# Attention units reordered on three engines, two causal heads per score matmul, extra matmuls only in a layer's first units

### Which function is being tuned?

```python
# layers 1 and 3: 32 query heads of 8, 8 key heads, no mask
scores = jnp.einsum('bkgsd,bktd->bkgst', qh, kh) / sqrt(8)
weights = jax.nn.softmax(scores, axis=-1)
out = jnp.einsum('bkgst,bktd->bkgsd', weights, vh)
# layer 2: 16 query heads of 16, 4 key heads, rms norm and rope on q and k, causal
scores = jnp.einsum('bgnqd,bgkd->bgnqk', qg, k) * scale
scores = jnp.where(causal, scores, -1e30)
out = jnp.einsum('bgnqk,bgkd->bgnqd', softmax(scores), v)
out = out.reshape(...) @ w_out.T
# the whole
x = x + xattn_L(layernorm(x), ctx, ctx)
x = x + ffn_L(layernorm(x), ...)      # L = 0, 1, 2, 3
```

### What does the change do?

From iteration 4 of each layer on, no extra matmuls are issued (EXTRA = 0). In layers 1 and 3 the row transposes move to the start of an iteration, the turned maxima between the two halves of it, and ScalarE copies the summed values one iteration earlier, between its two exponentials; the ring's plan follows. GpSimd adds a group's result one step later and after the split of the maxima. In layer 2 the second score product of two heads that share a key block goes in one matmul of twice the columns.

```diff
@@ -45,6 +45,7 @@
 ST_BANK = 3
 OT_BANK = 7
 LAG = 4
+EXTRA = 0
 G_BANK, U_BANK, LOGIT_BANK = 4, 5, 7
 ROUTED = (12, 8, 32, 8)
 ROUTER_AT = (0, 12, 20, 52)
@@ -146,6 +147,12 @@
             g = (s - 7) // 2 if s % 2 else -1
         return g if 0 <= g < self.groups else None
 
+    def out_at(self, s):
+
+        if self.causal:
+            return self.group_at(s)
+        return (s - 6) // 2 if s % 2 == 0 and 0 <= (s - 6) // 2 < self.groups else None
+
     def late(self, n):
 
         first = (0, 2) if self.causal else (2, 5)
@@ -162,20 +169,36 @@
         if marked:
             self.marks[key] = len(self.marks) + 1
 
+    def take_max(self, s, pair):
+        if s < self.units:
+            for c in (2 * pair, 2 * pair + 1):
+                self.take(("max", s, c), "a_max", self.chunk0 + s * self.chunks + c + 1)
+
+    def take_step(self, s):
+        if self.step_at(s) is not None:
+            self.take(("mT", self.step_at(s)), "a_mT", self.step0 + self.step_at(s) + 1)
+
+    def take_rows(self, s):
+        for n in self.tb_at(s):
+            self.take(("tb", n), "qT_ready", self.tb0 + n + 1)
+
     def plan(self):
 
         for n in self.tb_at(-1):
             self.take(("tb", n), "qT_ready", self.tb0 + n + 1)
         for s in self.iterations():
-            if s < self.units:
-                for c in range(self.chunks):
-                    self.take(("max", s, c), "a_max", self.chunk0 + s * self.chunks + c + 1)
-            if self.step_at(s) is not None:
-                self.take(("mT", self.step_at(s)), "a_mT", self.step0 + self.step_at(s) + 1)
+            if not self.causal:
+                self.take_rows(s)
+            self.take_max(s, 0)
+            if not self.causal:
+                self.take_step(s)
+            self.take_max(s, 1)
+            if self.causal:
+                self.take_step(s)
             if self.group_at(s) is not None:
                 self.take(("sum", self.group_at(s)), "a_div", self.group0 + self.group_at(s) + 1)
-            for n in self.tb_at(s):
-                self.take(("tb", n), "qT_ready", self.tb0 + n + 1)
+            if self.causal:
+                self.take_rows(s)
             tail = s - self.units
             if self.L == 1 and tail == 0:
                 for i in (0, 1):
@@ -674,11 +697,11 @@
                                            .rearrange("p (i u d) -> p i u d", u=2, d=8), ALU.add
                                            ).then_inc(sem("a_done"), 1)
 
-                for n in range(hd.steps + 3):
-                    if not hd.causal and 0 <= n - 3 < hd.groups:
-                        add(n - 3)
+                for n in range(hd.steps + 4):
                     if n < hd.steps:
                         split_max(n)
+                    if not hd.causal and 0 <= n - 4 < hd.groups:
+                        add(n - 4)
                     for t in hd.late(n):
                         low(t)
 
@@ -985,11 +1008,10 @@
                     for r in (0, 1):
                         pe.matmul(banks[r][:, :, 0:P], identb[:, :], mask_k[:, 0:S], start=True, stop=False,
                                   skip_group_check=True)
-                    for i in (0, 1):
-                        for r in (0, 1):
-                            ins = pe.matmul(banks[r][:, i, :], kbuf[rows[r], k, b * S + tt * P:b * S + (tt + 1) * P],
-                                            qT[rows[r], b, 2 * k + i, tt * P:S], start=False, stop=i == 1,
-                                            skip_group_check=True)
+                    for r in (0, 1):
+                        ins = pe.matmul(banks[r], kbuf[rows[r], k, b * S + tt * P:b * S + (tt + 1) * P],
+                                        qT[rows[r], b, 2 * k:2 * k + 2, tt * P:S], start=False, stop=True,
+                                        skip_group_check=True)
                     ins.then_inc(sem(f"a_st{tt}"), 1)
 
                 def scores_in(U, half):
@@ -1049,21 +1071,27 @@
                     to_rows(n, 4 if n else 0)
                 for s in hd.iterations():
                     sU, vU = s - LAG, s - LAG - 1
-                    extra = 4 if not hd.causal or s < LAG else 2
+                    extra = 4 if s < LAG else EXTRA
+                    if not hd.causal:
+                        for n in hd.tb_at(s):
+                            to_rows(n, extra)
                     scores_in(sU, 0)
                     if s < hd.units:
                         queries_in(s)
                     maxima_in(s, 0)
                     values(vU, 0)
                     values(vU, 1)
+                    if not hd.causal and hd.step_at(s) is not None:
+                        turn_max(hd.step_at(s), extra)
                     scores_in(sU, 1)
                     maxima_in(s, 1)
-                    if hd.step_at(s) is not None:
+                    if hd.causal and hd.step_at(s) is not None:
                         turn_max(hd.step_at(s), 0 if hd.tb_at(s) else extra)
                     if hd.group_at(s) is not None:
                         turn_sums(hd.group_at(s))
-                    for n in hd.tb_at(s):
-                        to_rows(n, extra)
+                    if hd.causal:
+                        for n in hd.tb_at(s):
+                            to_rows(n, extra)
                     tail = s - hd.units
                     if L == 1 and tail == 0:
                         turn_keys()
@@ -1238,6 +1266,25 @@
                     act.wait_ge(sem("ring_full"), hd.full(("tb", n)))
                     act.copy(qf[:, n * 512:(n + 1) * 512], ps[:, hd.bank(("tb", n)), :]).then_inc(sem("qT_ready"), 1)
 
+                def sums_out(s):
+
+                    g = hd.out_at(s)
+                    if g is not None:
+                        done = g + 1 if hd.causal else 2 * g + 2
+                        act.wait_ge(sem("a_pv"), hd.unit0 + done)
+                        if g >= 2:
+                            act.wait_ge(sem("ring_full"), hd.full(("sum", g - 2)))
+                        act.copy(ot[:, g % 2, :], ps[:, OT_BANK, 0:S]).then_inc(sem("a_ot"), 1)
+
+                def max_out(s):
+
+                    n = hd.step_at(s)
+                    if n is not None:
+                        act.wait_ge(sem("ring_full"), hd.full(("mT", n)))
+                        if n >= 2:
+                            act.wait_ge(sem(hd.m_sem(n - 2)), 32 * hd.m_uses(n - 2))
+                        act.copy(mT[:, n % 2, :], ps[0:32, hd.bank(("mT", n)), 0:P]).then_inc(sem("a_mT"), 1)
+
                 for n in hd.tb_at(-1):
                     rows_out(n)
                 if L != 2:
@@ -1247,12 +1294,11 @@
                 for s in hd.iterations():
                     sU = s - LAG
                     tail = s - hd.units
-                    g = hd.group_at(s)
-                    if g is not None:
-                        act.wait_ge(sem("a_pv"), hd.unit0 + s - LAG - 1)
-                        if g >= 2:
-                            act.wait_ge(sem("ring_full"), hd.full(("sum", g - 2)))
-                        act.copy(ot[:, g % 2, :], ps[:, OT_BANK, 0:S]).then_inc(sem("a_ot"), 1)
+                    if hd.causal:
+                        sums_out(s)
+                    else:
+                        for n in hd.tb_at(s):
+                            rows_out(n)
                     for half in (0, 1):
                         if 0 <= sU < hd.units:
                             act.wait_ge(sem(f"a_st{half}"), hd.unit0 + sU + 1)
@@ -1262,14 +1308,13 @@
                             dst = e[:, sU % 2, half, 0:2 * w].rearrange("p (a b) -> p a b", a=2)
                             src = ps[:, ST_BANK + 2 * half:ST_BANK + 2 * half + 2, 0:w]
                             act.activation(dst, src, ACT.Exp, scale=hd.scale).then_inc(sem(f"a_e{half}"), 1)
-                    n = hd.step_at(s)
-                    if n is not None:
-                        act.wait_ge(sem("ring_full"), hd.full(("mT", n)))
-                        if n >= 2:
-                            act.wait_ge(sem(hd.m_sem(n - 2)), 32 * hd.m_uses(n - 2))
-                        act.copy(mT[:, n % 2, :], ps[0:32, hd.bank(("mT", n)), 0:P]).then_inc(sem("a_mT"), 1)
-                    for n in hd.tb_at(s):
-                        rows_out(n)
+                        if not hd.causal and half == 0:
+                            sums_out(s)
+                            max_out(s)
+                    if hd.causal:
+                        max_out(s)
+                        for n in hd.tb_at(s):
+                            rows_out(n)
                     for t in hd.high_at(s):
                         high(L, t)
                     if L == 2 and tail == 0:

```

### What did one profiled run look like?

The page is one execution under the profiler, slowest core; times in us unless marked ns, Lnnn a source line. Parts: engine busy times, 40 slices in busy tenths (PEclk is TensorE's granted clock), DMA queues, the critical chain, the costliest instruction groups (busy, mean ns, idle before and its releaser), DMA issues.

```text
span 1033.5 us, 15598 instructions
## 1 busy us (share of the span) xinstructions
PE 875.4 (85%) x5533; PEld 605.7 (59%) x5574; DVE 634.2 (61%) x1341; ACT 375.8 (36%) x596; POOL 272.4 (26%) x339
## 2 busy tenths in 40 slices
PE   5389968889869808888699999999998798896998
PEld 2367745445457604555677777777776444553665
DVE  7666576677754585344555555555555677777544
ACT  3122236666603322444132232322222276664000
POOL 6444201111143231002014444444441011113020
PEclk9999968999969958999689999999999699998799
DMA  7523100000321000000033535353430000002001
GB/s 199 117 74 107 56 1 3 4 4 3 81 57 31 11 0 1 3 2 33 1 97 114 145 109 140 107 140 107 140 107 21 1 3 3 4 3 65 20 1 41
DMA packets 21141, 55.70 MB, mean 54 GB/s; under 512 B 4434, under 2 KB 8618, under 8 KB 20774
## 3 DMA queue, kind: packets, MB, share of 16 engines
q1 hardware_dynamic: 21084, 54.94, 18.7%
HBM read 51.46 MB, written 2.90 MB: 53 GB/s over the span
## 4 chain that ended last, share of the span: by engine, by line
PE 73%; DVE 15%; issue 6%; ACT 3%; POOL 1%; DMA 1%; SPq 0%; ACTq 0%; DVEq 0%; POOLq 0%
PE ps L79 14%; PE ps L80 13%; PE ps L81 13%; PE ps L887 7%; PE ps L1024 6%; PE ps L970 4%; DVE mx L1555 3%; PE ps L925 2%; PE ps L903 2%; DVE bst L1326 2%; PE ps L739 1%; PE ps L1120 1%; PE ps L944 1%; DVE root L1341 1%; PE ps L990 1%
## 5 line engine op out<-in xcount | busy, mean ns | idle before, releaser
L1555 DVE TENSOR_REDUCE mx<-ps 128x2 f32<-128x512 f32 (+1 forms) x320 | 196.5, 659 | 113.3 <-PE ps L925 68.7
L1264 ACT ACTIVATE e<-ps 128x1024 f32<-128x1024 f32 (+1 forms) x160 | 156.2, 983 | 56.1 <-PE ps L970 36.0
L79 PE MATMUL ps<-zhl,wh 128*128 128x512 f32 x352 | 144.4, 410 | 0.0
L628 POOL TENSOR_TENSOR wh<-raw,one 128x768 fp32r<-128x768 f32 (+1 forms) x48 | 69.2, 1441 | 276.0 <-PE ps L81 255.7
L80 PE MATMUL ps<-zhl,wh 128*128 128x512 f32 x352 | 141.2, 401 | 0.0
L81 PE MATMUL ps<-zhl,wl 128*128 128x512 f32 x352 | 140.8, 400 | 0.0
L1220 ACT CAST qT<-e 128x512 fp32r<-128x512 f32 x96 | 59.5, 620 | 207.9 <-DVE e L1495 195.4
L1502 DVE TENSOR_TENSOR qT<-e,qT 128x512 fp32r<-128x512 f32 x96 | 86.5, 901 | 65.9 <-ACT qT L1220 64.5
L1483 DVE TENSOR_TENSOR e<-e,ps 128x512 f32<-128x512 f32 x80 | 55.0, 688 | 78.9 <-PE ps L81 78.9
L631 POOL TENSOR_TENSOR wl<-raw,wh 128x768 fp32r<-128x768 f32 (+1 forms) x48 | 97.9, 2039 | 3.8
L887 PE MATMUL ps<-mask_k,identb 128*128 128x512 bf16 x253 | 75.9, 416 | 26.1 <-DVE mx L1555 19.4
(11 more groups left out here) (187 smaller groups left out, 1309.9 us busy)
## 6 DMA issues: line engine op xcount, KB each, us to landing
qT<-wsc SPq DMA_DIRECT2D x38, 512.0 KB, 4.1
raw<-in_experts SPq DMA_DIRECT2D x40, 384.0 KB, 4.4
kbuf<-kst SPq DMA_DIRECT2D x8, 832.0 KB
raw<-in_experts SPq DMA_DIRECT2D x8, 256.0 KB, 3.4
raw<-in_experts SPq DMA_DIRECT2D x4, 512.0 KB, 3.7
kbuf<-kst SPq DMA_DIRECT2D x2, 800.0 KB
qT<-mT SPq DMA_DIRECT2D x80, 8.0 KB
x<-in_x SPq DMA_DIRECT2D x2, 512.0 KB, 4.7
```

The source lines that it names most:

```text
L79: pe.matmul(out, Lh, Rh, start=start and first, stop=False, skip_group_check=True)
L628: pool.tensor_tensor(wh[:, eb, 0:cols], raw[:, eb, 0:cols], one[:, :].broadcast_to([P, cols]), ALU.mult).then_inc(sem(f"f{L}_hi{eb}"), 1)
L1264: act.activation(dst, src, ACT.Exp, scale=hd.scale).then_inc(sem(f"a_e{half}"), 1)
L1555: dve.tensor_reduce(columns, rows, AX_X, ALU.max).then_inc(sem("a_max"), 1)
```

### What were the times without the change?

| | before |
|---|---|
| median of 3 executions | 1038.02 us (1035.84 to 1038.14) |
| profiled execution | 1035.33 us, span 1033.5 us |
| TensorE busy | 875.4 us (85%) |
| VectorE busy | 634.2 us (61%) |
| ScalarE busy | 375.8 us (36%) |
| GpSimd busy | 272.4 us (26%) |
| extra matmuls, line 887 | 75.9 us busy, 26.1 us idle before them |
| row maxima, line 1555 | 196.5 us busy, 113.3 us idle before them |
| mean granted TensorE clock | 0.927 of full speed |

### What was expected?

The prediction took TensorE at full clock as busiest in attention, with VectorE's work and ring handovers limiting the gain. Its sum was 1038 - 31 (layers 1 and 3) - 5 (causal layer) = 1002, given as 1003 us, between 986 and 1026.

### Faster or slower?

The kernel now needs 2.2% more time.

Slower: the changed kernel took 1060.16 us (median of 4 executions, 1054.12 to 1065.68) against 1037.84 us before (4 executions, 1035.84 to 1038.14), a ratio of 1.0218 with a 95% interval of 1.014 to 1.0296. The profiled execution took 1065.67 us, with a span of 1063.9 us and a mean granted TensorE clock of 0.852 (before: 1035.33, 1033.5 and 0.927).

The account below looks back on a forecast made before the run.

Parts of the forecast that it names:

- 31 us for layers 1 and 3: Layers 1 and 3: dropped extra matmuls and new order save 1.1 us per pair, over 14 pairs and two layers.
- 5 us for the causal layer: Causal layer: dropping 22 extra matmuls and joining two heads' score products, with some of both gains lost, saves 5 us.
- the busy share: TensorE in layers 1 and 3: share stays near three quarters as pairs shorten, so half clock is unlikely; slower 0.10.
- 9.8 us per pair: Layers 1 and 3, slower case: at half clock TensorE's 4.9 us of work per pair become 9.8; slower 0.10.
- 64 us for two layers: Layers 1 and 3, slower case: half clock adds 2.3 x 28 = 64 us, to about 1100 us; slower 0.10.
- 6.4 us for a pair: Layers 1 and 3: a pair of units falls from 7.5 to 6.4 us, above VectorE's own work of about 5.5 us.
- 1 to 2 were forecast: Causal layer: joining two heads halves the score instructions and gives 1 to 2 us.
- about 5 were forecast: Causal layer: dropping 22 extra matmuls, at most 0.34 us each and less back to back, gives about 5 us.

### Why was the prediction wrong?

The forecast was 1003 us; the kernel took 1060.16 us against 1037.84 us before.

**The main cause.** TensorE ran at half clock for 314 of the 1063.9 us after the change and for 151 of 1033.5 us before it. What that cost against the kernel before lies mostly in one stage: the last expert stage, which the change does not touch, runs at half clock (1.2 instead of 2.4 GHz) for its first 61.5 us after the change and for its first 3.9 us before it. It took 94.7 us instead of 69.5 us: 25.2 of the 30.4 us by which the span of the profiled execution grew (1033.5 to 1063.9 us). The stage begins at half clock in every trace. How long it stays there depends on when it begins, which any change further up moves: with the kernel before and nothing but four matmuls of 16 columns ahead of this stage, 0.85 us of work, the kernel took 1060.18 us, the stage 93.1 us, half clock 58 us. What holds the clock down is most likely the bias product of two rows ahead of every six full matmuls: with its rows filled up with zeros the clock rose after 3.7 us, the stage took 57.4 us and the changed kernel 1020.83 us. That is one run and one trace, but the rises of the clock point the same way: in six of the seven traces with the two-row product the clock rose 0.67 to 0.82 us after one of these products began (in the kernel before 0.29 us after one), though one begins only every 3.58 us at half clock. So the start of the stage seems to decide how many of these products pass until the clock can rise: 3.9 us in the kernel before, which was luck, and 22 to 61.5 us in the other six. That last step is read from the traces, not tried.

**The steps that failed.** The sum was 1038 us less 31 us for layers 1 and 3 and less 5 us for the causal layer. Against the kernel before, layers 1 and 3 took 12.3 us more and not 31 us less (+9.7 and +2.6 us), because the clock in them was assumed to stay at full speed and because the gain at full clock was half of what was forecast. This difference of 43 us is the larger part of the miss against the forecast. The smaller, 25.2 us, is that the sum had only the attention layers in it. The stages in between and behind were taken as fixed, because their instructions are. Their clock isn't. The trace of before had the warning: half clock from 947 to 968 us and a stage full of matmuls that began inside that stretch.

**The clock in the attention layers.** The prediction held it unlikely that the clock falls without the extra matmuls, as the busy share stays near three quarters and no gap gets longer. It never rose properly: in layer 1 it reached full for 3.4 us at 157 us, fell at 160 us, and stayed at half until 232 us, with TensorE busy 19.0 us of the first 20 and 20.00 of 20 us from 180 us on; in layer 3 the same from 829 to 881 us. Pairs of units took 9.9 us there. The busy share was the wrong measure: it was 20.00 of 20 us at half clock after, and 17.8 of 20 us at full clock before. With the extra matmuls dropped in the old order, all else as before, the same came (half clock for 96 us in layer 1, 85 us in layer 3, and 1066.61 us for the kernel), so it is their absence and not the order. The forecast of what would happen without full clock, 9.8 us per pair, nearly fits the 9.9 us measured; what was too high was the price of 64 us for two layers, and the reason given for holding it unlikely, the busy share, doesn't hold. The stretch ended by itself after 72 and 51 us, and the net cost was 9.7 and 2.6 us, since the rest of each layer was faster. Why it ended then isn't shown.

The Trainium skill, "TensorE: Matmul & The Clock Gate", section "What's actually happening", says that the throttled state is the default and that a monitor sets the clock by how busy TensorE has been. The stretch at half clock from 947 to 968 us in the kernel before agrees in part: TensorE was idle from 950 to 957 us in it, but the clock fell already at 947.4 us, after gaps of 1.4, 0.5 and 0.9 us and as products of 16 and 8 columns began. 61.5 us of half clock with TensorE at 20.00 of 20 us do not fit "busy" as the profile counts it. A matmul with 2 or 24 rows counts as a full one in that column.

**Raising and holding.** With the extra matmuls kept to iteration 12 in layers 1 and 3 the clock was full from 169 us on and stayed so without them to the end of the layer; layer 1 took 107.8 us against 113.2 before, layer 3 108.3 against 114.8, and the kernel 1016.81 us, inside the predicted range of 986 to 1026 us. These two layers were 24 us shorter than after the change, so half clock cost about as much there as in the last stage. The first four iterations are too few: in them no second scores and no values run yet, and the full clock reached by their end was lost 3.4 us later, as the matmuls without extra ones began.

**The gain in layers 1 and 3 at full clock.** The prediction took 6.4 us for a pair, 1.1 less than 7.5. Measured are 6.9 us, 0.6 less: the direction was right, the size half. Of the 0.6 us, dropping the extra matmuls alone gave 0.3 us (7.2 us for a pair in the old order at full clock) and the new order the other 0.3 us. VectorE's work is no bound (15.8 of 20 us); TensorE is at 19.5 of 20. With the extra matmuls in place the new order costs time instead: a pair took 7.8 us against 7.5 in the old one. From TensorE's timeline after, one half of an iteration at full clock and the values behind it:

```profile
248.95 0.50 PE L993 MATMUL ps<-qT,kbuf 26*128 26x256 f32 x4
249.56 1.00 PE L948 MATMUL ps<-kbuf,qT 24*128 24x256 f32 x4
250.49 1.07 PE L1046 MATMUL ps<-e,v 128*32 128x256 f32 x16
```

Scores (L993) and maxima (L948) of one half read different rows (partitions 0 and 32 against 64 and 96) and overlap when both may start, eight matmuls in about 0.5 us (208.53 to 208.98 us in the kernel before, and still so in the other half after the change, 248.14 to 248.59 us). In the half shown the maxima start after the scores and take 1.54 us together with them (248.95 to 250.49). The same parting is there in the new order with the extra matmuls back (208.84 to 210.33 us) and in the old order without them (264.07 to 265.77 us); so with either part of the change alone. That it is their wait for a ring bank that parts them is read from the waits of 235 to 275 us (the weight loads of the maxima, for VectorE: total, times, longest), not tried:

```profile
PEld ps L948 <- DVE mx L1600: 3.4, 12, 0.5
```

**The causal layer.** The prediction took 5 us of gain; measured are 4.4 us (71.4 to 67.0 us), and the clock stayed at 1.00 there. This part was right. The order of the units doesn't change in this layer, so two runs part its two terms: with the joined products and the extra matmuls back the layer took 70.6 us, so joining gives about 0.8 us (1 to 2 were forecast), and with the extra matmuls dropped in the kernel before it took 67.7 us, so dropping them gives about 3.7 us (about 5 were forecast).

### What carries over to other kernels?

A change in one stage can be paid in another that it doesn't touch: list, for every TensorE-bound stage behind the change, at what clock it starts and how long it needs to rise, and treat that as an unknown of tens of microseconds. Extra matmuls are to be removed only after the stretch in which the clock has risen to stay, and matmuls of few rows in a regular pattern are suspect whenever a busy TensorE stays at half clock. Both remedies of this case (extra matmuls up to iteration 12, 1016.81 us; the bias product with all rows, 1020.83 us) weren't tried together. A kernel whose times agree within 0.3% can still stand on a lucky start; shift one stage by a microsecond of idle work and look before trusting a difference of 2%.

### What did the runs show of the hardware that was not expected?

- TensorE was busy 20.00 of 20 us and at half clock for 61.5 us on end (the last stage after the change), and nearly all of 71.7 us in layer 1; 19.5 to 19.8 of 20 us and at half clock for most of 96 us in layer 1 of the old order without extra matmuls.
- Added work of 0.85 us, by which the last stage started 1.1 us later, turned 3.9 us of half clock into 58 us.
- In six of seven traces a busy TensorE got its full clock back 0.67 to 0.82 us after the start of a 2-row product, in the 7th to the 18th tile of the stage.
- A matmul of 2 rows and 512 columns costs more than one of 128 rows: at full clock a tile of seven takes 2.02 us with it and 1.63 us with all rows filled, though its weight load is as long (181 ns for 2 rows, 187 ns for 128). The Trainium skill, "TensorE: Matmul & The Clock Gate", section "LDWEIGHTS (loading the stationary operand)", has it that the load's time goes by columns and not by rows; the two loads agree with that.
- Executions of one kernel on one chip spread over 32 us (1050 to 1082 us, old order without extra matmuls), with the mean clock from 0.876 to 0.839.
